# Modulated attention on 48-row stacks with halved value sums, and projections as three float32r products

**Trace summary.** How to read it: one execution, slowest core, us unless ns; L and a number is a source line. 1 busy time by engine, 2 the same in 40 slices (tenths; PEclk the granted TensorE clock), 3 DMA queues, 4 the chain that set the end, 5 groups by cost and what they waited for, 6 DMA issues and landing times. The chain is left out here.

```text
span 3720.8 us, 59887 instructions
## 1 busy us (share of the span) xinstructions
PE 3322.3 (89%) x20946; PEld 1853.6 (50%) x21026; DVE 2474.7 (67%) x4221; ACT 1680.8 (45%) x2668; POOL 1562.4 (42%) x1396
## 2 busy tenths in 40 slices
PE   8989999999999998999869956868788997999995
PEld 3322222222455454554545546634465476888884
DVE  3679999996666426666542267977786844565664
ACT  2247777776444433444213345511464213444444
POOL 3232222222788704888426604144563332323231
PEclk9989999999999999999969977889899998999997
DMA  8832322222012072111432241354553113443433
GB/s 207 226 114 70 77 72 66 66 66 71 26 46 84 13 237 80 51 46 53 140 102 86 86 157 54 141 144 110 150 171 107 46 35 119 107 128 102 127 100 102
DMA packets 314146, 370.69 MB, mean 100 GB/s; under 512 B 56434, under 2 KB 244868, under 8 KB 312900
## 3 DMA queue, kind: packets, MB, share of 16 engines
q1 hardware_dynamic: 268436, 304.79, 26.1%
q0 software_dynamic: 34592, 54.08, 7.3%
q10 hardware_dynamic: 10896, 8.92, 0.8%
HBM read 227.76 MB, written 127.27 MB: 95 GB/s over the span
## 5 line engine op out<-in xcount | busy, mean ns | idle before, releaser
L719 DVE TENSOR_REDUCE heads_mx<-modulated_ring 128x1 f32<-128x512 f32 x976 | 628.0, 683 | 36.8 <-PE modulated_ring L636 30.9
L709 ACT ACTIVATE modulated_probs<-modulated_scores 128x1024 f32<-128x1024 f32 x512 | 496.1, 1021 | 143.8 <-PE modulated_scores L657 143.7
L1183 POOL TENSOR_TENSOR causal_total<-causal_total,causal_probs 128x1024 f32<-128x1024 f32 x96 | 229.6, 2392 | 53.0 <-ACT causal_probs L1090 44.7
L1183 POOL TENSOR_TENSOR meta_total<-meta_total,meta_probs 128x1024 f32<-128x1024 f32 x96 | 229.6, 2392 | 52.8 <-ACT meta_probs L1090 44.5
L3549 POOL DMA_INDIRECT scratch_acc<-expert_y,expert_idx x64 | 100.7, 1573 | 358.0 <-DVE expert_y L3681 337.0
L1112 DVE TENSOR_REDUCE meta_mx<-meta_maxima 128x2 f32<-128x1024 f32 x120 | 146.8, 1223 | 108.6 <-PE meta_maxima L975 108.6
L1112 DVE TENSOR_REDUCE causal_mx<-causal_maxima 128x2 f32<-128x1024 f32 x120 | 146.8, 1223 | 108.0 <-PE causal_maxima L975 108.0
L3590 PE MATMUL expert_bank<-expert_x_high,expert_w_high 128*128 128x512 f32 x512 | 202.2, 395 | 3.7 <-DVEq L65 2.2
L3590 PE MATMUL expert_bank<-expert_x_low,expert_w_high 128*128 128x512 f32 x512 | 200.6, 392 | 0.0
L3590 PE MATMUL expert_bank<-expert_x_high,expert_w_low 128*128 128x512 f32 x512 | 200.4, 391 | 0.0
L1090 ACT ACTIVATE causal_probs<-causal_scores 128x1024 f32<-128x1024 f32 x128 | 125.3, 1024 | 140.2 <-PE causal_scores L1003 134.1
(11 more groups left out here) (591 smaller groups left out, 8211.2 us busy)
## 6 DMA issues: line engine op xcount, KB each, us to landing
scratch_v<-proj_v SPq DMA_DIRECT2D x8, 1024.0 KB, 6.6
ahead_ctx<-scratch_ctx SPq DMA_DIRECT2D x16, 512.0 KB, 5.5
scratch_M<-steps_snap SPq DMA_DIRECT2D x16, 512.0 KB, 3.1
chunk_raw_v<-scratch_v SPq DMA_DIRECT2D x64, 128.0 KB, 2.8
chunk_mem<-scratch_M SPq DMA_DIRECT2D x32, 256.0 KB, 3.0
first_wgu<-x_WgT SPq DMA_DIRECT2D x8, 1024.0 KB, 4.9
first_wgu<-x_WuT SPq DMA_DIRECT2D x8, 1024.0 KB, 7.0
first_wd<-x_WdT SPq DMA_DIRECT2D x8, 1024.0 KB, 5.6
```

What stands on the lines that cost most here:

```text
L709: nc.scalar.activation(probs[u % NPROBS][i][:], sc[i][:], ACT.Exp, scale=SCALE).then_inc(s_exp, 1)
L719: V.tensor_reduce(mx[h % 2][:, x // 2, 1 - j % 2, j // 2, x % 2:x % 2 + 1], ring[bank_of["max", 4 * m + j]][:], AX.X, ALU.max).then_inc(s_ ...
L1183: G.tensor_tensor(total[g % 2][:], total[g % 2][:], probs[u % NPROBS][:], ALU.add).then_inc(s_add, 1)
```

**Old kernel.**

| what | value |
|---|---|
| median of 3 runs | 3719.9 us (3712.08 to 3720.89) |
| the profiled execution | 3722.59 us, its span 3720.8 us |
| projections | about 0 to 210 us |
| modulated attention | about 212 to 890 us |
| stretch 60 to 90 us | PE busy 30.00 us, DVE 14.66, ACT 6.90; clock 1.00; DMA share 0.86 |
| stretch 300 to 800 us | PE busy 490.17 us, DVE 484.53, ACT 385.94; clock 1.00; DMA share 0.27 |
| VectorE idle before maxima reductions, 250 to 850 us | 21.2 us, and 3.3 us before the reciprocals |
| one projection chunk | 21.4 us from the first q matmul to the next chunk's (63.15 to 84.52 us) |

**Reference program.**

```python
# hidden_states: 4 x 1024 x 256, 16 heads of 16
q = (hidden_states @ Wq + bq).reshape(b, s, NH, HD).transpose(0, 2, 1, 3)
k = (hidden_states @ Wk + bk).reshape(b, s, NH, HD).transpose(0, 2, 1, 3)
v = (hidden_states @ Wv + bv).reshape(b, s, NH, HD).transpose(0, 2, 1, 3)
scores = jnp.einsum('bhqd,bhkd->bhqk', q, k) / jnp.sqrt(jnp.asarray(HD, q.dtype))
mod = jax.nn.sigmoid(hidden_states @ cg_W + cg_b + (cons_vec @ am_W + am_b))
scores = scores * mod.transpose(0, 2, 1)[..., None]
probs = jax.nn.softmax(scores, axis=-1)
ctx = jnp.einsum('bhqk,bhkd->bhqd', probs, v).transpose(0, 2, 1, 3).reshape(b, s, h)
causal_ctx = _mha(hidden_states, hidden_states, ca_Win, ca_bin, ca_Wout, ca_bout, CAUSAL_HEADS)
```

**Patch.** The projections' x and weights are cut on ScalarE and VectorE into a float32r high part and a low part, and each product becomes three float32r matmuls (high x high, and the two mixed ones). x is loaded into one buffer instead of two. q and k leave as two float32r parts instead of three bf16 ones. In the attention a head's stack is three 16-row products (48 rows) and 16 shift rows, so a head fills 64 rows, and two heads lie in the two row halves. The maxima use the 48 rows. The value matmuls are cut into two halves of 256 queries, and the order within a unit becomes: half the values, two maxima, two scores, twice.

```diff
-        PARTS = {"q": 3, "k": 3}
+        PARTS = ("q", "k")
-        xT = [st.sb(f"xT{j}", [P, KD, CH]) for j in range(2)]
+        xT = st.sb("xT", [P, KD, CH])
+        x_high, x_low = ([st.sb(f"x_{n}{j}", [P, KD, CH], F32R) for j in range(2)] for n in ("high", "low"))
...
-        part = {x: st.sb(x + "_part", [P, KD, n, CH], BF16) for x, n in PARTS.items()}
+        part = {x: st.sb(x + "_part", [P, KD, 2, CH], F32R) for x in PARTS}
...
                     for kd in range(KD):
-                        lhs, rhs = (x[:, kd, m * P:(m + 1) * P], wv[:, kd, :]) if kind == "v" else (w[kind][:, kd, m * P:(m + 1) * P], x[:, kd, :])
-                        last = nc.tensor.matmul(to[:], lhs, rhs, start=(kd == 0), stop=(kd == KD - 1))
+                        if kind == "q" and m == 0:
+                            dve_s.wait(pe, ("x", c, kd))
+                        for n, (i, j) in enumerate(((0, 0), (1, 0), (0, 1))):
+                            lhs, rhs = (x[i][:, kd, part_of], y[j][:, kd, :]) if kind == "v" else (y[j][:, kd, part_of], x[i][:, kd, :])
+                            last = nc.tensor.matmul(to[:], lhs, rhs, start=(kd == 0 and n == 0), stop=(kd == KD - 1 and n == 2))
...
+            def lower_parts(c):
                 for m in range(KD):
-                    act_s.wait(dve, (kind + "_high", c, m))
...
+                    dve_s.done(V.tensor_tensor(part["q"][:, m, 1, :], q_full[:, m, :], part["q"][:, m, 0, :].bitcast(F32), ALU.subtract), ("q_low", c, m))
...
             def load(c):
-                if c >= 2:
-                    mm.wait(pool, ("v", c - 2, TT - 1))
-                loaded[c % 2].done(pool.dma_start(xT[c % 2][:], rows(io["hT"])[:, :, c * CH:(c + 1) * CH]))
+                if c:
+                    mm.wait(pool, ("gate", c - 1, 0))
+                    dve_s.wait(pool, ("x", c - 1, KD - 1))
+                loaded.done(pool.dma_start(xT[:], rows(io["hT"])[:, :, c * CH:(c + 1) * CH]))
...
-QUERY_PARTS, KEY_PARTS = (0, 1, 2, 0, 1, 0), (0, 0, 0, 1, 1, 2)
+QUERY_PARTS, KEY_PARTS, HEAD_LOADS = (0, 1, 0), (0, 0, 1), 13
...
     for e in range(2):
-        rows_at = (0, 16, 32, 48, 64, 80) if e == 0 else (64, 80, 96, 112, 0, 16)
-        for at, n in zip(rows_at, numbers):
...
+        for n, x in enumerate(numbers):
+            at = 64 * e + HD16 * n
...
                 for x in range(2):
-                    o = place(2 * i + x)
-                    last = nc.tensor.matmul(sc[i][:, x, :], ks[s][:, o, t * P:(t + 1) * P], qs[s][:, o, half * CH:(half + 1) * CH], start=True, stop=True)
+                    r = slice(64 * x, 64 * x + 64)
+                    last = nc.tensor.matmul(sc[i][:, x, :], ks[s][r, i, t * P:(t + 1) * P], qs[s][r, i, half * CH:(half + 1) * CH], start=True, stop=True)
                 last.then_inc(s_sc, 1)
 
-            def values(u):
+            def values(u, part):
                 g, h, half, t = split(u)
-                pe.wait_ge(s_exp, 2 * u + 2)
-                if t == 0 and h:
-                    pe.wait_ge(s_got, h)
+                cols = slice(part * CH // 2, (part + 1) * CH // 2)
...
                 for j in range(Q):
-                    last = nc.tensor.matmul(acc[32 * j:32 * j + 32, :], vs[g % SLOTS][:, t, j, :], probs[u % NPROBS][j // 2][:, j % 2, :],
-                                            start=(t == 0), stop=(t == KT - 1))
-                last.then_inc(s_val, 1)
+                    last = nc.tensor.matmul(acc[32 * j:32 * j + 32, cols], vs[g % SLOTS][:, t, j, :], probs[u % NPROBS][j // 2][:, j % 2, cols],
+                                            start=(t == 0 and part == 0), stop=(t == KT - 1 and part == 1))
...
             for u in range(UNITS):
-                if u + AHEAD < UNITS:
-                    maxima(u + AHEAD, 0)
-                if u >= LAG:
-                    values(u - LAG)
-                if u + AHEAD < UNITS:
-                    maxima(u + AHEAD, 1)
-                if u in turns:
-                    turn_shift(turns[u])
-                for i in range(2):
-                    scores(u, i)
+                for part in range(2):
+                    if u >= LAG:
+                        values(u - LAG, part)
+                    if part == 0 and u in turns:
+                        turn_shift(turns[u])
+                    if u + AHEAD < UNITS:
+                        maxima(u + AHEAD, part)
+                    scores(u, part)
```

More of the change, by code:

```diff
@@ L213, in project_hidden @@
         GROUPS, WIDE, QT = 4, P // 4, CH // 4
-        PARTS = {"q": 3, "k": 3}
+        PARTS = ("q", "k")
         WHOLE = ("q2", "k2")
         FIRST_MAX, HEADS_AT, LAST_CHUNK, Q, KT = NCH - MAX_AHEAD // 3, 3, NCH - 1, 4, T // P
-        w = {x: st.sb("w_" + x, [P, KD, D]) for x in T_KINDS}
-        wv, wg = st.sb("wv", [P, KD, 2 * D]), st.sb("wg", [P, KD, WIDE])
+        w_high, w_low = ({x: st.sb(f"w_{x}_{n}", [P, KD, 2 * D if x == "v" else D], F32R) for x in (*T_KINDS, "v")} for n in ("high", "low"))
+        wg = st.sb("wg", [P, KD, WIDE])
         bias = {x: st.sb("b_" + x, [P, KD]) for x in (*PARTS, *WHOLE)}
@@ L223, in project_hidden @@
         one, modb, gate = st.sb("one", [1, 1]), st.sb("modb", [P, 1]), st.sb("gate", [P, QT])
-        xT = [st.sb(f"xT{j}", [P, KD, CH]) for j in range(2)]
+        xT = st.sb("xT", [P, KD, CH])
+        x_high, x_low = ([st.sb(f"x_{n}{j}", [P, KD, CH], F32R) for j in range(2)] for n in ("high", "low"))
         mod = [st.sb(f"mod{j}", [P, KD, CH]) for j in range(2)]
-        full = {x: st.sb(x + "_full", [P, KD, CH]) for x in PARTS}
+        q_full = st.sb("q_full", [P, KD, CH])
         whole = {x: [st.sb(f"{x}_whole{j}", [P, KD, CH]) for j in range(2)] for x in WHOLE}
-        part = {x: st.sb(x + "_part", [P, KD, n, CH], BF16) for x, n in PARTS.items()}
-        rest = {x: [st.sb(f"{x}_rest{m}", [P, CH]) for m in range(KD)] for x in PARTS}
+        part = {x: st.sb(x + "_part", [P, KD, 2, CH], F32R) for x in PARTS}
         v1, v2 = st.sb("v1", [P, TT, H16, 32]), st.sb("v2", [P, TT, D])
+        w = {x: whole[y][1][:, n, :].rearrange("p (k n) -> p k n", k=KD) for x, y, n in (("q", "q2", 0), ("k", "q2", 1), ("q2", "k2", 0), ("k2", "k2", 1))}
+        w["v"] = v2[:].rearrange("p (k t) n -> p k (t n)", k=KD)
         BANKS = 4
@@ L243, in project_hidden @@
         main = [x for x in jobs if x[0] != "max"]
-        act_names, dve_names = [("gate", 0, 0)], []
+        splits = [("x", 0, 0), ("w", "q", 0), ("x", 0, 1), ("w", "k", 0)] + [("w", x, 0) for x in (*WHOLE, "v")]
+        x_next = lambda c: [("x", c + 1, kd) for kd in range(KD)] * (c < LAST_CHUNK)
+        act_names, dve_names = [("gate", 0, 0)] + splits, list(splits)
         for c in range(NCH):
-            act_names += [("q_high", c, 0), ("q_high", c, 1)] + [(x, c, m) for m in range(KD) for x in ("k", "k_high")]
-            act_names += [("gate", c + 1, 0) if c < LAST_CHUNK else ("turn", 0, 0)] + [(x, c, m) for x in WHOLE for m in range(KD)]
-            dve_names += [("q", c, 0), ("q", c, 1)] + [(x + step, c, m) for x in PARTS for step in ("_rest", "_middle", "_low") for m in range(KD)]
+            act_names += [("q_high", c, 0), ("q_high", c, 1)] + [("k_high", c, m) for m in range(KD)]
+            act_names += [("gate", c + 1, 0) if c < LAST_CHUNK else ("turn", 0, 0)] + x_next(c) + [(x, c, m) for x in WHOLE for m in range(KD)]
+            dve_names += [(x, c, m) for x in ("q", "q_low", "k") for m in range(KD)] + x_next(c)
             dve_names += [(x, c, t) for t in range(TT) for x in ("v_narrow", "v")]
@@ L252, in project_hidden @@
         bank_of = lambda job: bank[place[job] % BANKS]
-        emptied = {"q": dve_s, "v": dve_s} | {x: act_s for x in ("gate", "turn", "k", *WHOLE)}
-        loaded = [st.moves(f"loaded{j}", credit=0, kept=True) for j in range(2)]
+        emptied = {x: dve_s for x in ("q", "k", "v")} | {x: act_s for x in ("gate", "turn", *WHOLE)}
+        loaded = st.moves("loaded", credit=0, kept=True)
         stored = {x: st.moves(f"stored_{x}", n, credit=0, kept=True) for x, n in {"q": KD, "k": KD, "v": 2}.items()}
@@ L312, in maxima @@
                 for j in range(Q):
-                    nc.tensor.matmul(ring[j][:], first["q"][head_rows(j), head_place(j), t * P:(t + 1) * P],
-                                           first["k"][head_rows(j), head_place(j), keys * CH:(keys + 1) * CH], start=True, stop=True).then_inc(s_max, 1)
+                    nc.tensor.matmul(ring[j][:], first["q"][product_rows(j), j // 2, t * P:(t + 1) * P],
+                                           first["k"][product_rows(j), j // 2, keys * CH:(keys + 1) * CH], start=True, stop=True).then_inc(s_max, 1)
             for job in jobs:
@@ L357, in make_gate, with high_part @@
                 act_s.done(nc.scalar.activation(gate[:], bank_of(job)[:, 0:QT], ACT.Sigmoid, bias=modb[:]), job)
+            def high_part(name):
+                kind, c, kd = name
+                if kind == "w":
+                    if c in ("q", "q2"):
```

(112 more changed lines are left out.)

49 lines of the change are left out of this document (20 added, 29 removed).

**Estimate beforehand.** VectorE's maxima reductions were taken to set the attention's pace, TensorE the projections'. Gains of 12 (attention) + 22 - 2 (projections, weight splitting) + 7 (between stages) = 39 us gave 3681 us, range 3655 to 3715.

**After the run.** Run time went up by 1.1%.

The changed kernel took 3763.56 us (median of 4 runs, 3740.6 to 3767.31) against 3720.39 us for the kernel before: a ratio of 1.0106, interval 1.0074 to 1.0139. It is 43 us slower. The rows of digits cut the span into 40 equal slices: PE is TensorE's busy share in tenths, PEclk the granted clock in tenths of full speed.

What follows compares the result with a forecast made beforehand.

Steps and rivals of the forecast that it cites:

- The head loads, taken as harmless: Between projections and attention: 12 loads a group instead of 24 halve the issue time; no cost counted later in the attention.
- The rival, loss of clock: Attention: TensorE, idle a fifth of each unit, loses full clock; a tenth of units costs about 39 us; slower: 0.07.
- The attention's 12 us: Attention: scores fall from 1.04 to about 0.5 us, TensorE gets slack, 12 of VectorE's about 24 us idle come back.
- The projections' 20 us net: Projections: chunks fall from 21.4 to 18.5 to 19 us, 22 us over eight, less 2 us for splitting weights.
- The price of the arithmetic: Projections: three float32r products take 0.69 us where float32 takes 0.87 us per 128-row by 512-column product.
- The start's 7 us: Between the stages: TensorE's 7.03 us wait for the second group's heads; 12 loads instead of 24 halve issue, gaining 7 us.

**Why the prediction was wrong.**

The kernel before took 3720.4 us. 3681 us were forecast, 3655 to 3715 with 8 chances in 10; the changed kernel took 3763.6, 1.1% slower.

**The main cause.** The softmax shift of each half goes to its rows by a small transfer that must land within about three units. In the changed kernel it meets the head loads of a later group, now 128 KB each in rows of 4 KB to 16 partitions, issued every 0.47 us. They fill all DMA engines for about 10 us (share 1.04 at 130 GB/s), and the shift lands after 9.8 us, where it took 4.0 at most before. TensorE stands still for 0.8 to 4.1 us each time, 36.5 us in all, and after most of these waits runs at 1.2 GHz for several microseconds (granted clock 0.52 in one such stretch). Thirteen of the 32 halves of the attention (a half is eight units) grow from 21.5 us to 22.4 to 30.4, 69 us together. With the loads issued five units later and nothing else changed the kernel took 3707.8 us; with the same bytes in rows of 2 KB, 3697.2 us; with one load under way at a time, 3695.9 us. Each removes 56 to 68 us, and the attention, which the change had lengthened from 701 to 772 us, takes 708, 695 and 702 us in them. What is then left is 12 to 25 us faster than the kernel before, not the 39 us forecast; the terms below say why.

**The head loads, taken as harmless.** This is the step that failed. The prediction looked at the loads only where the attention begins, counted half as many transfers as half the issue time, and put their cost in the rest of the stage at nothing; they cost 69 us there, through the shift that waits beside them. Bytes were unchanged (1.5 MB a group), but what is offered per issue doubled, from 64 to 128 KB, and the price of a row is not proportional: 0.125 us of an engine for 2 KB as before (0.527 x 5 us x 16 over 336 rows), 0.52 us for 4 KB when issued back to back, 0.21 us alone. The Trainium skill (SBUF — State Buffer, Door 1: The DMA port swizzle) says that bandwidth depends on how many of the 16 ports the partitions reach; 16 neighbouring partitions reach four of them. By its figure of 435 GB/s for all ports an estimate for four would be 109 GB/s. The loads here ran above it: 130 GB/s when overfull, and 138 to 141, all that was offered, in transfers of half the size. But successive transfers of a load go to different ranges of 16 partitions and several are under way at once, so the estimate for one transfer bounds none of these figures. That transfers offered faster than they land hold each other up is shown; that the ports do it is not, nor at what rate it begins.

**The rival, loss of clock.** It was priced at 39 us or more, and the clock did fall. But its reason, that TensorE would idle for a fifth of each unit, was wrong: in an undisturbed stretch (250 to 260 us) TensorE is busy 9.9 us of 10, and with one load at a time the matmuls are the same and the granted clock is 1.00 from 300 to 800 us. In the changed kernel, from 250 us to the end of the attention, it fell only behind a standstill for the shift.

**The attention's 12 us.** They were to come from VectorE's idle time, once TensorE had slack, its work falling to 2.1 us a unit. Scores of two heads side by side did work: two matmuls of 64 rows take 0.4 us together. But by the starts of the groups a unit's scores went from 0.97 us to 0.7, not to 0.5, and its value matmuls, cut in two, from 1.0 us to 1.14, where no change was forecast. A unit went from 2.62 to 2.50 us, and TensorE has no visible slack in it: it and VectorE are busy 9.9 and 9.8 of 10 us. How much of its times is waiting for VectorE was not separated. Yet an undisturbed half took 21.46 us against 21.36 before, so the gain was none. Two things account for it. The new order puts the turning of the shift ahead of the maxima; TensorE waits 0.77 us for VectorE, and VectorE then 0.92 us with the ring of banks empty, once a half. And VectorE itself needs about 21 us a half: 32 reductions at 0.63 us are 20.2, and the small operations come on top. With the turn moved behind two maxima a half fell by 0.45 us only. The 0.655 us a reduction that was read as VectorE's own pace probably held small waits: back to back after the change they take 0.63.

**The projections' 20 us net.** The sum came out, the attention begins 22.2 us earlier, but in part by luck. Each of the eight chunks was to become 2.4 to 2.9 us shorter. From one chunk's gate matmuls to the next chunk's, the first four together became only 1.1 us shorter, the fifth 8.5 us (21.6 against 30.1), and the last three with what follows them 12.5 us. In that fifth chunk TensorE of the kernel before waited 5.2 us for ScalarE, which the forecast did not count on; with the head loads in rows of 2 KB the changed kernel had a stall of 9.4 us in the same chunk, and its attention began 4.3 us later. The price of the arithmetic was right: three float32r matmuls go by at 0.23 us each. Of the chunk that ends at 91 us, 17.6 us are TensorE's work and 3.8 us a wait for the next x, whose load lands after 10.3 us in the median (5.0 before), with the DMA engines at a share of 0.95 (60 to 90 us). Whether the full engines or the single buffer of x cost more there was not separated.

**The start's 7 us.** Between the stages 7 us were to come from waiting less for the second group's heads; about half came. TensorE waits 2.42 us for the second group's heads instead of 7.03, but the loads fill the engines here too, and it goes on at half clock: from the attention's first matmul to its first turned shift 25.0 us instead of 28.5.

**What to carry to other kernels.**

When a change keeps the bytes of a load but makes each transfer larger, look at what is offered per microsecond to how few partitions, and at which small, urgent transfer is in flight at that moment; a share of the DMA engines near 1 at a moderate rate is the sign. Loads that are needed only much later cost little if they are paced or sent just after the urgent transfer. Where half clock followed a standstill of TensorE, the two together cost about twice the standstill here, and an engine that was relieved gives nothing back while another one is full.

**What the runs showed of the hardware that was not expected.**

- The same 4 KB row from memory to one of 16 partitions keeps a DMA engine busy for 0.52 us when 128 KB transfers are issued every 0.47 us, and for 0.21 us when they go one at a time. The share of busy DMA engines therefore counts being held up: 0.40 of 300 to 800 us in the changed kernel, 0.27 with one load at a time, at no fewer GB/s (63 and 69).
- A transfer from the GpSimd queue is slowed by a full SyncE queue: the shift's landing is 9.8 us beside a group's loads and 2.9 us when the same bytes come in smaller transfers.
- Float32r matmuls of 48 or 64 rows in the two row halves run side by side like the bf16 ones of 64 rows in the kernel before (two in 0.40 us): two take 0.40 to 0.53 us.
